# Attention edges of a graph kernel rebuilt: two plain gathers and a VectorE sum in place of an accumulating gather

## The chip, the cores and the metric

The kernel runs on one core of a Trainium2 chip. Time is device time of one launch in microseconds (us), the median of three runs; lower is better. A profiled execution, one single run, is where all rows below come from. Engines: TensorE (PE; its weight loads are PEld), VectorE (DVE), ScalarE (ACT), GpSimd (POOL), SyncE (SP).

## What is computed

A graph of 6,250 nodes and 206,250 edges sorted by destination passes through two message-passing layers with a normalisation after each. Each node has 160 numbers: 64 scalars and 32 vectors of three components. The change touches only the edge part of the first, the attention layer:

```python
msg_s = (s_n @ Ws_src)[src] + (s_n @ Ws_dst)[dst]
msg_v = einsum('ncx,cd->ndx', v_n, Wv_src)[src] + einsum(..., v_n, Wv_dst)[dst]
w1 = rbf @ W_rbf                                   # 16 -> 224 numbers per edge
m1_s, m1_v = _cg_tp(msg_s, msg_v, y0, y1, w1[...])  # products with y, dot, cross
a = leaky(m1_s @ W_alpha).reshape(e, H, AS_); a = sum(a * alpha_dot, -1)
val_s = m1_s @ Ws_val; val_v = einsum(..., m1_v, Wv_val)
val_v = val_v * sigmoid(val_s @ Wg)[..., None]; val_s = sigmoid(val_s)
m2_s, m2_v = _cg_tp(val_s, val_v, y0, y1, w2_...)   # a second set of products
h = concat(m2_s @ Ws_vlin, m2_v @ Wv_vlin)          # stored for the later stage
# softmax of a over each destination, weighted sum of h, then the second layer
```

`_cg_tp` multiplies scalars and vectors of an edge by y0 (one number) and y1 (three), and forms dot and cross products of the vectors with y1. All is fp32.

## The kernel before

The program is a chain of stages, each a block in which every engine has its own instruction list, with semaphores between them: node norm and tables (`attention_input`), the edges (`attention_edges`), softmax, aggregation, output, the second layer's edges (`conv_edges`) and output. Only `attention_edges` and the weight layout that it reads are changed.

`attention_edges` works in 404 steps (`SUPER`) of 512 edges: 128 partitions by 4 edges. Tables `tab_src` and `tab_dst` in DRAM hold the mapped nodes, 160 numbers each. For a step t:

- POOL issues four indirect DMAs from `tab_src` into `msg` (L466), one for each of the 4 columns of edges, and later, when these have landed, four from `tab_dst` with `compute_op=ALU.add` into the same tile (L474). The index columns stand in an SBUF tile `idx`. POOL's body m holds the first kind for t = m and the second for t = m-1; `msg` has eight buffers.
- DVE waits for the step's gathers and multiplies the vectors by three rotations of y1 (three instructions of L502, with y copied to PSUM first: `ya`, `yb`, `yc`; the third product `minus` lies in PSUM too), forms the cross product (L516, L517) and the dot (L531), and multiplies by the edge weights in PSUM (L535 to L544) into `first`. It does the same a second time for the gated values (L554 to L593), and also the last product and sum of the values (L584, L597) and the logits (L590, L603). L525 is the product from which PE makes the edge weights.
- PE makes the weights (L679, 4 matmuls), transposes `first` (L612) through two banks `b_t`, maps it (L629 to L631), transposes the second set (L621) through the same two banks, and maps that (L639 to L641). An fp32 matmul that is no transpose shows as two instructions.
- ACT copies each transposed bank to SBUF (L707, L711), applies relu and sigmoid to the maps (L700 to L702), scales the gated values by y0 (L763) and copies the values out (L717, L718).
- SP issues the direct loads (indices, y, `rin`) and the stores of `hout`.

The bodies are software pipelined by hand: in body m an engine works on several steps, `t = m + offset`, in a written order, each piece behind its semaphore waits. A wait on one piece holds all that is behind it on that engine. The first write of DVE's body m is for step m, PE's is for steps m-1, m-4 and m-3.

Of the kernel before, what the change touches and what calls it, by code (L numbers as in the profile page):

```python
# [21 lines left out]
ALU = mybir.AluOpType  # L22
# [5 lines left out]
P = 128  # L28
# [3 lines left out]
V3 = 3 * CV  # L32
# [16 lines left out]
    ("iota", 128, 128), ("wy", 64, WY), ("m1_0", 128, 200), ("m1_1", 128, 96), ("m1_2", 96, 96), ("val_t", 64, 128),  # L49
# [312 lines left out]
def attention_edges(nc, g):  # L362

    w, psum, banks, io = g["w"], g["psum"], g["banks"], g["io"]
    with ExitStack() as ctx:
# [6 lines left out]
        y_early = [sb(f"y_early{u}", [P, 4, 6]) for u in range(4)]  # L372
        y_late = [sb(f"y_late{u}", [P, 4, 6]) for u in range(4)]
        yy = [sb(f"yy{u}", [P, 4]) for u in range(2)]
        msg = [sb(f"msg{u}", [P, 4, C]) for u in range(8)]
        rin = [sb(f"rin{u}", [64, 512]) for u in range(4)]
        rbfy = [sb(f"rbfy{u}", [64, 256]) for u in range(2)]
        diag, plus = sb("diag", [P, 4, 3, CV]), sb("plus", [P, 4, 3, CV])
        cross, dot = sb("cross", [P, 4, 3, CV]), sb("dot", [P, 4, CV])
# [3 lines left out]
        gated = [spare[:, 1664 * u:1664 * u + 1664].rearrange("p (k b c) -> p k b c", k=4, c=CV) for u in range(4)]  # L383
        second = [sb(f"second{u}", [P, 4, 256]) for u in range(2)]
        scored, bent = sb("scored", [P, 4, 72]), sb("bent", [P, 4, CV])
        logit = [sb(f"logit{u}", [P, 16]) for u in range(2)]
        path2 = sb("path2", [P, 4, V3])
# [3 lines left out]
        second_t = [sb(f"second_t{b}", [P, 512]) for b in range(3)]  # L391
        idx_in, early_in, late_in, rin_in, gathered = ([sem(f"{x}{u}") for u in range(4)] for x in (
            "idx_in", "early_in", "late_in", "rin_in", "gathered"))
        fetched = [sem(f"fetched{u}") for u in range(2)]
# [3 lines left out]
        ya_done, yb_done, yc_done, spread, outer_done, cross_done, dot_done, first_done = (sem(x) for x in (  # L398
            "ya_done", "yb_done", "yc_done", "spread", "outer_done", "cross_done", "dot_done", "first_done"))
        gate_done, outer2_done, bent_done, rest_done, scored_done, logit_done, path2_done, values_done = (sem(x) for x in (  # L400
            "gate_done", "outer2_done", "bent_done", "rest_done", "scored_done", "logit_done", "path2_done", "values_done"))
# [7 lines left out]
        b_t, b_m = banks[2:4], psum[:, 4:6, :]  # L409
        b_h = banks[6].rearrange("p (k c) -> p k c", c=256)  # L410

        minus = banks[7][:, 0:384].rearrange("p (k x c) -> p k x c", k=4, x=3)
        ya = banks[7][:, 384:404].rearrange("p (k j) -> p k j", k=4)
        yb = banks[7][:, 404:424].rearrange("p (k j) -> p k j", k=4)
        yc = banks[7][:, 424:436].rearrange("p (k j) -> p k j", k=4)
        adot = banks[7][:, 436:508]
# [8 lines left out]
        with nc.Block() as block:  # L425
            @block.sync
            def _(sp):
                def body(m):
                    t = m + 4
# [4 lines left out]
                    if t.inside(SUPER):  # L434
                        wait(sp, yb_done, t.n - 3)
                        sp.dma_start(y_early[t.slot4][:, :, :].rearrange("p k j -> p (k j)"), io["ey6"][t.n])\
                            .then_inc(early_in[t.slot4], 16)
                    t = m + 5
                    if t.inside(SUPER):
                        wait(sp, gathered[t.slot4], 64 * t.quarter)  # L440
                        sp.dma_start(idx[t.slot4][:, :], io["eidx"][t.n]).then_inc(idx_in[t.slot4], 16)
                    t = m + -1
# [38 lines left out]
            def _(dve):  # L481
# [6 lines left out]
                def cyclic(y5, d):  # L488

                    return y5[:, :, d:d + 3].unsqueeze(3).to_broadcast(three)  # L490
# [1062 lines left out]
```

## Time and profile before

| what | value |
|---|---|
| median of 3 runs | 8650.68 us (8644.97 to 8659.24) |
| the profiled execution | 8657.29 us, span 8655.5 us |
| busy share PE / PEld | 85% / 72% |
| busy share DVE / ACT / POOL | 86% / 61% / 73% |
| attention edges, first gather to last | 110.24 to 5225.19 us |
| mean granted clock of TensorE | 0.928 |

The profiled execution is 6.6 us above the median. The busy shares are over the whole span; since the stages have different limits, the stage that is changed has to be read by itself. The stage takes about 5115 us of 8655. In the timeline views each line is the start, the duration, the engine and source line, what it writes and reads, and in brackets the idle time before it and what released it.

### The profile page before, as it was taken

What the parts mean: (1) busy time and instruction counts of PE and PEld (TensorE: products, weight loads), DVE (VectorE), ACT (ScalarE), POOL (GpSimd) and SP (SyncE); (2) the same over time, 40 slices, a digit from 0 to 9 for tenths busy, and PEclk for the clock granted to TensorE, in tenths of its full rate; (3) what the DMA queues carried; (4) which work ended last, traced back from release to release, by engine and by line L of the source; (5) the groups of instructions that cost most, each with busy time, mean ns of one, the idle gap of its engine ahead of it and who ended that gap; (6) DMA issues with size and microseconds to landing.
All of it is one profiled execution on the core that took longest, in us unless ns stands there. A gap on an engine that the chain in (4) does not pass through costs nothing. (4 is left out here: it accounts for less than half of the span.)

```text
span 8655.5 us, 200076 instructions
## 1 busy us (share of the span) xinstructions
PE 7364.3 (85%) x48227; PEld 6250.9 (72%) x48227; DVE 7436.2 (86%) x18662; ACT 5250.9 (61%) x17834; POOL 6308.5 (73%) x5500
## 2 busy tenths in 40 slices
PE   5888888888888888888888884999888888888888
PEld 4778878778888787887778874788655555555556
DVE  6777777777777777777777777999899999999999
ACT  3555555555555555555555553343677777777776
POOL 4888888888888888888888881676477777777773
PEclk7999998999999898999999997999999999999999
DMA  4444444444444444444444442786333333333332
GB/s 114 91 91 90 91 92 90 90 91 91 91 91 90 91 90 91 91 92 90 90 90 91 90 94 63 230 237 192 79 93 89 89 89 89 88 89 89 89 88 60
DMA packets 945179, 856.40 MB, mean 99 GB/s; under 512 B 413920, under 2 KB 752480, under 8 KB 944352
## 3 DMA queue, kind: packets, MB, share of 16 engines
q0 software_dynamic: 397056, 413.20, 26.1%
q1 hardware_dynamic: 547232, 436.34, 17.7%
q10 hardware_dynamic: 576, 4.01, 0.1%
q14 instruction: 282, 2.31, 0.1%
q8 instruction: 33, 0.54, 0.0%
HBM read 704.54 MB, written 148.44 MB: 99 GB/s over the span
## 5 line engine op out<-in xcount | busy, mean ns | idle before, releaser
L474 POOL DMA_INDIRECT ae_msg<-tab_dst,ae_idx x1616 | 2515.0, 1556 | 492.4 <-issue 449.2
L1228 POOL DMA_INDIRECT agg<-tab_conv,ce_idx x1808 | 1708.7, 945 | 789.5 <-issue 630.7
L466 POOL DMA_INDIRECT ae_msg<-tab_src,ae_idx x1616 | 1615.1, 999 | 562.5 <-issue 492.4
L1317 PE MATMUL psum<-ce_prod,ce_plain 128*128 128x384 f32 x3616 | 1539.7, 508 | 328.3 <-DVE ce_prod L1290 275.7
L711 ACT ACTIVATE ae_second_t<-psum 128x512 f32<-128x512 f32 x1212 | 732.6, 604 | 1235.1 <-PE psum L621 1231.6
L1302 ACT ACTIVATE ce_prod<-ce_raw,ce_y 128x64 f32<-128x64 f32 x5424 | 1464.4, 333 | 0.0
L502 DVE TENSOR_TENSOR ae_diag<-ae_msg,psum 128x384 f32<-128x384 f32 x404 | 224.0, 554 | 1008.6 <-DMA ae_msg<-tab_dst,ae_idx 1008.6
L1300 ACT ACTIVATE ce_prod<-ce_raw,ce_y 128x160 f32<-128x160 f32 x1808 | 752.7, 416 | 515.4 <-DVE ce_raw L1249 515.4
L1319 PEld LDWEIGHTS psum<-ce_prod,ce_plain 128*128 128x128 f32 x3616 | 687.6, 190 | 479.5 <-issue 1.4
L679 PE MATMUL psum<-pack_sb,ae_rbfy 32*128 32x224 f32 x3232 | 498.3, 431 | 613.1 <-DVE ae_first L544 602.4
L629 PE MATMUL psum<-pack_sb,ae_first_t 128*128 128x200 f32 x3232 | 968.5, 386 | 2.2 <-ACT ae_first_t L707 2.0
L1317 PEld LDWEIGHTS psum<-ce_prod,ce_plain 128*128 128x128 f32 x3616 | 547.0, 191 | 475.3 <-DVE ce_plain L1278 343.5
L679 PEld LDWEIGHTS psum<-pack_sb,ae_rbfy 32*128 32x128 f32 x3232 | 330.1, 212 | 697.5 <-issue 533.7
L639 PE MATMUL psum<-pack_sb,ae_second_t 128*128 128x96 f32 x3232 | 665.8, 288 | 108.7 <-ACT ae_second_t L711 103.6
L707 ACT ACTIVATE ae_first_t<-psum 128x512 f32<-128x512 f32 (+1 forms) x1212 | 692.6, 610 | 35.9 <-PE psum L612 35.5
L631 PE MATMUL psum<-pack_sb,ae_first_t 96*128 96x96 f32 x3232 | 708.7, 306 | 0.0
L934 POOL TENSOR_TENSOR ag_exval<-ag_val,ag_wide 128x384 f32<-128x384 f32 x452 | 438.2, 969 | 358.2 <-ACT ag_exval L952 194.3
L612 PE MATMUL psum<-pack_sb,ae_first 128*128 128x128 f32 (+1 forms) x4848 | 691.8, 281 | 0.3 <-ACT ae_first_t L707 0.3
L630 PEld LDWEIGHTS psum<-pack_sb,ae_first_t 128*128 128x128 f32 x3232 | 684.5, 219 | 0.1
L630 PE MATMUL psum<-pack_sb,ae_first_t 128*128 128x96 f32 x3232 | 651.9, 287 | 0.0
L639 PEld LDWEIGHTS psum<-pack_sb,ae_second_t 128*128 128x128 f32 x3232 | 487.3, 190 | 223.3 <-issue 150.2
L1319 PE MATMUL psum<-ce_prod,ce_plain 128*128 128x96 f32 x3616 | 646.8, 261 | 0.0
(214 smaller groups left out, 19212.7 us busy)
## 6 DMA issues: line engine op xcount, KB each, us to landing
ag_val<-h_dram SPq DMA_DIRECT2D x452, 320.0 KB, 3.4
h_dram<-ae_hout SPq DMA_DIRECT2D x404, 320.0 KB
agg<-in_query SPq DMA_DIRECT2D x452, 128.0 KB
ae_rin<-in_rin SPq DMA_DIRECT2D x404, 128.0 KB, 3.1
agg<-tab_conv,ce_idx POOLq DMA_INDIRECT x1808
ae_msg<-tab_src,ae_idx POOLq DMA_INDIRECT x1616
ae_msg<-tab_dst,ae_idx POOLq DMA_INDIRECT x1616, 3.6
ce_idx<-in_eidx SPq DMA_DIRECT2D x452, 4.0 KB
```

The lines of the kernel that those rows point to most:

```text
L466: pool.indirect_dma_start(msg[t.slot8][:, k, :], None, g["tab_src"], bass.IndirectOffsetOnAxis(ap=idx[t.slot4][:, k:k + 1], axis=0))\
L474: pool.indirect_dma_start(msg[t.slot8][:, k, :], None, g["tab_dst"], bass.IndirectOffsetOnAxis(ap=idx[t.slot4][:, 4 + k:5 + k], axis=0), c ...
L629: pe.matmul(b_m[:, i, 0:200], first_t[0][:, e], w("m1_0"), start=True, stop=False)
L630: pe.matmul(b_m[:, i, 200:296], first_t[1][:, e], w("m1_1"), start=False, stop=False)
L639: pe.matmul(b_h[:, i, 0:96], second_t[0][:, e], w("m2_0"), start=True, stop=False, skip_group_check=True)
L679: ins = pe.matmul(b_w[:, k, :], rbfy[t.slot][q:q + 32, e:e + P], w("wy")[q:q + 32, :], start=True, stop=True)
L711: act.activation(second_t[b][:, :], b_t[(b + 1) % 2][:, :], ACT.Copy).then_inc(kept2, 1)
L1228: pool.indirect_dma_start(node[t.slot8][:, k, :], None, g["tab_conv"], bass.IndirectOffsetOnAxis(ap=idx[t.slot8][:, k:k + 1], axis=0))\
L1300: act.activation(prod[t.slot][:, k, 0:160], raw[t.slot][:, k, 0:160], ACT.Identity, scale=y[t.slot8][:, k, 0:1])
L1302: ins = act.activation(prod[t.slot][:, k, 192 + 96 * x:256 + 96 * x], raw[t.slot][:, k, 160:WW], ACT.Identity, scale=y[t.slot8][:, k, x + ...
L1317: pe.matmul(b_a[t.slot], plain[t.slot4][:, k, :], prod[t.slot][:, k, 96:480], start=(k == 0), stop=False, skip_group_check=True)
L1319: ins = pe.matmul(b_a[t.slot][:, 96:384].rearrange("p (x c) -> p x c", x=3)[:, :, CS:96], plain[t.slot4][:, k, :], prod[t.slot][:, k, 0:96 ...
```

## The change

- **Gathers.** POOL issues eight plain indirect DMAs a step, four into `from_src` and four into `from_dst` (four buffers each), without accumulation and without a wait between them. DVE adds the two tiles into `work` (a 128x640 addition), one step ahead of its use.
- **y from SBUF.** The copies of y into PSUM go (three a step). SP loads y already rotated in three forms: 9, 11 and 3 numbers per edge. The three first products become one instruction of 128x1152 into `outer`; of the second set the products with y are one of 128x512 (`diag2`, four blocks, y and |y1|^2) and one of 128x768 (`pair2`). The dot's last addition (L593) becomes a fourth term of its reduction, and the former `bent` product is in `diag2`. The `minus` products and the constant `adot` move from PSUM to SBUF.
- **Edge weights.** `rbfy` becomes 128x128 in place of 64x256, `wy` is laid out with zeros so that 64 partitions serve one matmul of a pair; still four matmuls of 224 columns a step.
- **Order.** DVE's second part works on step m-3 and its last on m-6 (before m-2 and m-4). PE and ACT have a new written order; the bank pair `b_h` for the values is doubled (bank 7 is free now), the transposed second set has two buffers, ACT's two value copies per half become two per step, and its sigmoid of each half is two instructions in place of one. The loops of POOL and DVE hold 4 steps in place of 8.

On POOL, in the repeated loop of this stage, two steps before (L466 from `tab_src`, L474 the accumulating kind):

```order
L466 DMA ae_msg<-tab_src,ae_idx 128x160 x4
L471 ISA
L474 DMA ae_msg<-tab_dst,ae_idx 128x160 x4
L97 REGISTER_ALU
L466 DMA ae_msg<-tab_src,ae_idx 128x160 x4
L471 ISA
L474 DMA ae_msg<-tab_dst,ae_idx 128x160 x4
```

and one step and the start of the next after:

```order
L97 REGISTER_ALU [waits ae_idx_in1]
L466 DMA ae_from_src<-tab_src,ae_idx 128x160 [waits ae_summed]
L466 DMA ae_from_src<-tab_src,ae_idx 128x160 x3
L470 DMA ae_from_dst<-tab_dst,ae_idx 128x160 x4
L97 REGISTER_ALU [waits ae_idx_in2]
```

The wait for the landed source rows is gone, and the eight gathers of a step stand together behind the wait for DVE's addition of four steps earlier. On DVE, the first half of a body before:

```order
L502 TENSOR_TENSOR ae_diag<-ae_msg,psum 128x384 [waits ae_rest_done]
L502 TENSOR_TENSOR ae_plus<-ae_msg,psum 128x384
L502 TENSOR_TENSOR psum<-ae_msg,psum 128x384
L509 TENSOR_TENSOR agg<-ae_mapped,agg 128x4x4x32 [waits ae_outer2_done,ae_scaled]
L516 TENSOR_TENSOR ae_cross<-ae_plus,psum 128x4x2x32 [waits ae_first_done,ae_outer_done]
L517 TENSOR_TENSOR ae_cross<-ae_plus,psum 128x4x32
L522 COPY psum<-ae_y_early 128x20 [waits ae_outer_done,ae_early_in1]
L525 TENSOR_TENSOR ae_rbfy<-ae_rin 64x256 [waits ae_pe_weights,ae_rin_in1]
```

and after:

```order
L487 TENSOR_TENSOR agg<-ae_mapped,agg 128x4x128 [waits ae_outer2_done,ae_scaled,ae_mapped_kept]
L494 TENSOR_TENSOR ae_work<-ae_from_src,ae_from_dst 128x4x160 [waits ae_first_done,ae_gathered2]
L502 TENSOR_TENSOR ae_outer<-ae_work,ae_y_early 128x1152 [waits ae_dot_done,ae_cross_done,ae_summed]
L511 TENSOR_TENSOR agg<-agg,ae_y_mid 128x512 [waits ae_rest_done,ae_yy_kept,ae_gate_done]
L519 TENSOR_TENSOR ae_work<-ae_outer 128x4x2x32 [waits ae_first_done,ae_outer_done]
L520 TENSOR_TENSOR ae_work<-ae_outer 128x4x32
```

The gathers are now waited for by the addition, behind the gate product (L487, before L509), and no operand of these six is in PSUM (`agg` is an SBUF tile whose space the stage borrows). On PE, the first part of a body before, the loop's first `ae_first` being the step m-1 that DVE has just made:

```order
L612 MATMUL psum<-pack_sb,ae_first 128x128 x4
L652 ISA
L97 REGISTER_ALU
L639 MATMUL psum<-pack_sb,ae_second_t 128x96
L640 MATMUL psum<-pack_sb,ae_second_t 128x96
L641 MATMUL psum<-pack_sb,ae_second_t 128x96
```

and after:

```order
L600 MATMUL psum<-pack_sb,ae_second 128x128 x4
L97 REGISTER_ALU
L611 MATMUL psum<-pack_sb,ae_first_t 128x200
L612 MATMUL psum<-pack_sb,ae_first_t 128x96
L611 MATMUL psum<-pack_sb,ae_first_t 128x200
L612 MATMUL psum<-pack_sb,ae_first_t 128x96
```

The second set's transposes and the maps of step m-2, turned in the body before, stand first now; the transposes of `first` come later in the body.

```diff
-                        pool.wait_ge(idx_in[t.slot4], 16 * (t.quarter + 1))
-                        wait(pool, first_done, t.n - 7)
-                            pool.indirect_dma_start(msg[t.slot8][:, k, :], None, g["tab_src"], ...)
-                                .then_inc(fetched[t.slot], 16)
-                    t = m + -1
-                        pool.wait_ge(fetched[t.slot], 64 * (t.half + 1))
-                            pool.indirect_dma_start(msg[t.slot8][:, k, :], None, g["tab_dst"], ...,
-                                                    compute_op=ALU.add)
-                                .then_inc(gathered[t.slot4], 16)
+                def body(t):
+                    pool.wait_ge(idx_in[t.slot4], 16 * (t.quarter + 1))
+                    wait(pool, summed, t.n - 3)
+                    for k in range(4):
+                        pool.indirect_dma_start(from_src[t.slot4][:, k, :], None, g["tab_src"], ...)
+                            .then_inc(gathered[t.slot4], 16)
+                    for k in range(4):
+                        pool.indirect_dma_start(from_dst[t.slot4][:, k, :], None, g["tab_dst"], ...)
+                            .then_inc(gathered[t.slot4], 16)
...
+                    t = m + 1
+                        dve.wait_ge(gathered[t.slot4], 128 * (t.quarter + 1))
+                        wait(dve, first_done, t.n - 1)
+                        dve.tensor_tensor(work[t.slot][:, :, 0:C], from_src[t.slot4][:, :, :], from_dst[t.slot4][:, :, :], ALU.add)
+                            .then_inc(summed, 1)
...
-                        for d, out in enumerate((diag[:, :, :, :], plus[:, :, :, :], minus)):
-                            ins = dve.tensor_tensor(out, v, cyclic(ya, d), ALU.mult)
+                        dve.tensor_tensor(outer[:, :, :, :, :], comps(work[t.slot][:, :, CS:C]).unsqueeze(2).to_broadcast([P, 4, 3, 3, CV]),
+                                          y_early[t.slot4][:, :, :].rearrange("p k (d x) -> p k d x", d=3).unsqueeze(4)
+                                          .to_broadcast([P, 4, 3, 3, CV]), ALU.mult).then_inc(outer_done, 1)
...
-                        dve.tensor_copy(ya, y_early[t.slot4][:, :, 1:6]).then_inc(ya_done, 1)
-                        dve.tensor_copy(yb, y_early[t.slot4][:, :, 1:6]).then_inc(yb_done, 1)
-                        dve.tensor_copy(yc, y_late[t.slot4][:, :, 2:5]).then_inc(yc_done, 1)
...
-                        for d, out in enumerate((diag[:, :, 0:3, :], plus[:, :, :, :], minus)):
-                            dve.tensor_tensor(out, here[:, :, 0:6:2, :], cyclic(yb, d), ALU.mult)
+                        dve.tensor_tensor(diag2[:, :, :, :], here[:, :, 0:4, :],
+                                          y_mid[t.slot4][:, :, 1:5].unsqueeze(3).to_broadcast([P, 4, 4, CV]), ALU.mult)
...
+                        dve.tensor_tensor(pair2[:, :, :, :, :],
+                                          gated[t.slot4][:, :, 0:3, :].unsqueeze(2).to_broadcast([P, 4, 2, 3, CV]),
+                                          y_mid[t.slot4][:, :, 5:11].rearrange("p k (d x) -> p k d x", d=2).unsqueeze(4)
...
-                        dve.tensor_tensor(second[t.slot][:, :, 224:256], dot[:, :, :], bent[:, :, :], ALU.add).then_inc(bent_done, 1)
+                        dve.tensor_reduce(rest[:, :, 224:256], diag2[:, :, :, :].rearrange("p k x c -> p k c x"), AX, ALU.add)
```

## Rows read from the trace of the kernel before

**Rows 1.** Windows view, 1000 to 3000 us: busy time, clock, DMA share.

```profile
1000.00:3000.00 2000.00, 1735.00 (x12640) 1601.77 (x12640) 1592.65 (x4268) 1149.98 (x3476) 1614.78 (x1264) 0.90 0.45 91
```

**Rows 2.** Groups by line, 1000 to 3000 us: busy, mean ns, idle before.

```profile
L474 POOL DMA_INDIRECT ae_msg<-tab_dst,ae_idx x632 | 983.4, 1556 | 192.6 <-issue 174.0 <-DMA ae_msg<-tab_src,ae_idx 18.6
L466 POOL DMA_INDIRECT ae_msg<-tab_src,ae_idx x632 | 631.6, 999 | 192.7 <-issue 192.7
...
L711 ACT ACTIVATE ae_second_t<-psum 128x512 f32<-128x512 f32 x474 | 286.5, 604 | 486.6 <-PE psum L621 485.3
```

**Rows 3.** Waits view, same stretch: total, times, longest.

```profile
DVE ae_diag L502 <- DMA ae_msg<-tab_dst,ae_idx: 384.1, 158, 2.7
PE psum L679 <- DVE ae_first L544: 223.7, 115, 2.7
```

**Rows 4.** Timeline of DVE and POOL over part of one body.

```profile
2016.49 0.95 POOL L466 DMA_INDIRECT ae_msg<-tab_src,ae_idx  x1 [0.30 <-issue]
...
2016.31 0.55 DVE L502 TENSOR_TENSOR ae_plus<-ae_msg,psum 128x384 f32<-128x384 f32 x1
2016.78 0.56 DVE L502 TENSOR_TENSOR psum<-ae_msg,psum 128x384 f32<-128x384 f32 x1
2017.24 0.68 DVE L509 TENSOR_TENSOR agg<-ae_mapped,agg 128x512 f32<-128x512 f32 x1
2017.84 0.41 DVE L516 TENSOR_TENSOR ae_cross<-ae_plus,psum 128x256 f32<-128x256 f32 x1
2018.17 0.28 DVE L517 TENSOR_TENSOR ae_cross<-ae_plus,psum 128x128 f32<-128x128 f32 x1
2018.37 0.17 DVE L522 COPY psum<-ae_y_early 128x20 f32<-128x20 f32 x1
...
2018.79 0.59 DVE L531 TENSOR_REDUCE ae_dot<-ae_diag 128x128 f32<-128x384 f32 x1
2019.30 0.67 DVE L535 TENSOR_TENSOR ae_first<-psum,ae_msg 128x512 f32<-128x512 f32 x1
2019.90 0.54 DVE L538 TENSOR_TENSOR ae_first<-psum,ae_msg 128x384 f32<-128x384 f32 x1
```

**Rows 5.** Timeline at four places: a gather and the DVE instructions beside it.

```profile
980.15 1.00 POOL L466 DMA_INDIRECT ae_msg<-tab_src,ae_idx  x1 [0.30 <-issue]
...
979.65 0.69 DVE L509 TENSOR_TENSOR agg<-ae_mapped,agg 128x512 f32<-128x512 f32 x1
...
4032.19 1.41 POOL L466 DMA_INDIRECT ae_msg<-tab_src,ae_idx  x1 [0.30 <-issue]
...
4032.10 0.68 DVE L509 TENSOR_TENSOR agg<-ae_mapped,agg 128x512 f32<-128x512 f32 x1
...
241.38 1.35 POOL L466 DMA_INDIRECT ae_msg<-tab_src,ae_idx  x1 [0.30 <-issue]
...
241.30 0.55 DVE L597 TENSOR_TENSOR ae_hout<-ae_path,ae_values 128x384 f32<-128x384 f32 x1
...
5102.95 1.60 POOL L474 DMA_INDIRECT ae_msg<-tab_dst,ae_idx  x1 [0.30 <-issue]
...
5102.86 0.28 DVE L593 TENSOR_TENSOR ae_second<-ae_dot,ae_bent 128x128 f32<-128x128 f32 x1
5103.06 0.55 DVE L597 TENSOR_TENSOR ae_hout<-ae_path,ae_values 128x384 f32<-128x384 f32 x1
```

**Rows 6.** Timeline of PE over one step at full clock.

```profile
2008.71 0.60 PE L621 MATMUL psum<-pack_sb,ae_second 128*128 128x128 f32 x4
...
2013.61 0.46 PE L639 MATMUL psum<-pack_sb,ae_second_t 128*128 128x96 f32 x2 [0.33 <-ACT ae_second_t L711]
...
2018.81 0.60 PE L621 MATMUL psum<-pack_sb,ae_second 128*128 128x128 f32 x4
```

**Rows 7.** Timeline at the stage's end: last gather, first instruction of softmax.

```profile
5223.64 1.55 POOL L474 DMA_INDIRECT ae_msg<-tab_dst,ae_idx  x1 [0.30 <-issue]
...
5276.19 0.28 DVE L858 MEMSET sm_carry<- 4x260 f32 x1 [2.77 <-PEq L425]
```

More of the change, by code:

```diff
@@ L371, in attention_edges @@
         idx = [sb(f"idx{u}", [P, 8], I32) for u in range(4)]
[L372 to L379, printed above, removed]
+        y_early = [sb(f"y_early{u}", [P, 4, 9]) for u in range(4)]
+        y_mid = [sb(f"y_mid{u}", [P, 4, 11]) for u in range(4)]
+        y_late = [sb(f"y_late{u}", [P, 4, 3]) for u in range(4)]
+        from_src = [sb(f"from_src{u}", [P, 4, C]) for u in range(4)]
+        from_dst = [sb(f"from_dst{u}", [P, 4, C]) for u in range(4)]
+        rin = [sb(f"rin{u}", [P, 256]) for u in range(4)]
+        rbfy = [sb(f"rbfy{u}", [P, P]) for u in range(2)]
+        work = [sb(f"work{u}", [P, 4, C + V3]) for u in range(2)]
+        outer, pair2 = sb("outer", [P, 4, 3, 3, CV]), sb("pair2", [P, 4, 2, 3, CV])
         first = [sb(f"first{u}", [P, 4, 352]) for u in range(2)]
@@ L569, in body @@
-                    t = m + -2
-                    if t.inside(SUPER):
-                        rest = second[t.slot]
-                        dve.wait_ge(outer2_done, t.n + 1)
-                        wait(dve, pe_turned2, 3 * t.n - 3)
-                        dve.wait_ge(first_done, last(t.n + 3, 1))
-                        dve.tensor_tensor(gated[t.slot4][:, :, 9:12:2, :], plus[:, :, 0:2, :], minus[:, :, 1:3, :],
-                                          ALU.subtract)
-                        dve.tensor_tensor(rest[:, :, 0:CV], plus[:, :, 2, :], minus[:, :, 0, :], ALU.subtract)
-                        dve.tensor_reduce(dot[:, :, :], diag[:, :, :, :].rearrange("p k x c -> p k c x"), AX, ALU.add).then_inc(rest_done, 1)
@@ L604, in body @@
                             .then_inc(logit_done, 1)
-                loop(dve, body, -1, SUPER + 4, SUPER)
+                loop(dve, body, -2, SUPER + 6, SUPER, 4)
             @block.tensor
@@ L642, in values_of @@
-                    ins.then_inc(pe_values, 1)
-                def body(m):
+                    here = second_t[t.slot]
+                    pe.wait_ge(kept2, 3 * t.n + 3)
+                    wait(pe, values_kept, t.n)
+                    for k in (2 * half, 2 * half + 1):
+                        pe.matmul(b_h[:, k, 0:96], here[0][:, edges(k)], w("m2_0"), start=True, stop=False, skip_group_check=True)
+                        pe.matmul(b_h[:, k, 96:192], here[1][:, edges(k)], w("m2_1"), start=False, stop=False, skip_group_check=True)
+                        ins = pe.matmul(b_h[:, k, 32:P], here[2][:, edges(k)], w("m2_2"), start=False, stop=True, skip_group_check=True)
@@ L660, in body @@
[L660 to L672 removed]
+                        wait(pe, kept2, 3 * a.n + 3)
```

415 lines of the change are left out of this document (199 added, 216 removed).

## The prediction

> **What bounds the kernel now.** Start with the stage, not the page. DVE's 86% and PE's 85% are means over stages with different limits; the windows view of 2000 us inside the changed stage [rows 1] holds 158 steps (each has one L502 group, see the 158 waits in [rows 3]), so a step takes 2000/158 = 12.66 us. In it DVE is busy 1592.65/158 = 10.08 us, ACT 7.28, PE 10.98 at a granted clock of 0.90. None of them fills the step. POOL's busy time is 10.22, which looks no fuller. But the grouped rows [rows 2] show that each of its gathers has idle time ahead of it that is put down to "issue", 0.30 us each: 983.4 + 192.6 + 631.6 + 192.7 = 2000.3 us. That is the whole window. POOL works from one end to the other at preparing indirect DMAs, 4 x (0.999 + 0.305) + 4 x (1.556 + 0.305) = 12.66 us a step. The waits agree: DVE's largest is for the gathers, 384.1 us or 2.43 a step, and PE's largest is for DVE [rows 3], which was late for the same reason. **POOL's issue rate is the bound**, not the bytes: the DMA share is 0.45.
>
> **The change, part by part.**
>
> *Gathers.* The four accumulating gathers cost 0.557 more each than the plain ones. Eight plain ones would take 8 x 1.304 = 10.43 us, or 8 x (0.96 + 0.305) = 10.12 with an undisturbed gather, of which the trace has 0.95 and 1.00 [rows 4, 5]. That all eight cost the same, whatever the table, is my assumption; the end on the other side is 1.556 again for four of them, no gain.
>
> *What a gather waits for.* The 999 of [rows 2] hides something. At 4032.19 the same gather takes 1.41, at 980.15 it takes 1.00 [rows 5]. What differs is L509, a DVE product whose two inputs are both in SBUF: in the first case it runs until 4032.78 and the gather ends 0.82 later; in the second it ends at 980.34 and the gather 0.81 later. L597, also with two inputs in SBUF, does the same at 241.38 (1.35). Where DVE runs L502, with one input in PSUM, the gather beside it keeps its 0.95 [rows 4]. So I read: about 0.13 us after its start (0.95 less 0.82) a gather needs something that an instruction with two SBUF inputs holds to its end; in between and later it does not care. In before five of DVE's 27 instructions a body have two SBUF inputs (L509, L525, L557, L593, L597), since y and one product stand in PSUM. **After the change nearly all of them have two SBUF inputs.**
>
> *How much.* Lengths of DVE instructions from start to next start [rows 4]: 128 columns 0.20, 256 0.33, 384 0.47, 512 0.60, so about 0.00104 us a column over 0.07. With two SBUF inputs there will be, per step: the addition 640 columns 0.73, `outer` 1152 1.27, gate 0.60, `diag2` 0.60, cross 0.33 and 0.20, `rbfy` 0.20, `pair2` 768 0.87, path2 0.47, the two subtractions 0.33 and 0.20, scored 288 0.37, hout 0.47. A gather whose moment falls at random meets one of length d with chance d/T and then waits d/2: the mean wait is the sum of squares over 2T, 4.54/2T = 2.27/T. The step is then T = 8 x 1.265 + 8 x 2.27/T, which gives T = 11.7: 1.6 us of waits. The moments aren't random, since DVE follows the gathers at a fixed distance, so the waits of one pattern may be half or one and a half times that: T from 10.9 to 12.5. I take 11.7, the mean.
>
> *The Trainium skill on this.* "SBUF — State Buffer", section "Who interferes with whom", says that a DVE instruction with two SBUF inputs contends with a GpSimd instruction that reads SBUF, which [rows 5] bear out. The same section infers that `tensor_tensor` does not hold up descriptor generation; by that the waits would be zero, the second case below.
>
> *DVE.* Its body before is 10.08 us busy [rows 1]. Out go three products of 0.47 for one of 1.27 (-0.14), the second three and `bent`, 1.61, for 0.60 + 0.87 (-0.14), three copies of about 0.10 (-0.30), L593 (-0.20), a third of `rbfy` (-0.14); in come the addition (+0.73) and 128 more columns in a reduction (+0.13). That makes 10.0: no change, under T. If it were exposed it would cost nothing until T falls below 10.
>
> *TensorE.* 80 matmul instructions before, 80 after. At full clock one step goes from 2008.71 to 2018.81 with 0.33 of waiting: 9.77 us of work [rows 6]. At the mean clock of 0.90 that is 10.9, still under 11.7. The 64-row weights matmuls are taken as equal to the 32-row ones, being of the same columns.
>
> *ACT* has 7.28 of 12.66; two more sigmoids and two fewer copies change little. The new order removes waits such as PE's for DVE, 223.7 us in the window, and ACT's for PE, 486.6 [rows 2, 3]. They are **not on the path**: POOL never waits for them. Their removal is worth nothing by itself and is what allows T below 12.7, since handing over within a body would not fit. *SP* issues one small load more per step, queued behind other waits, four or five steps ahead of POOL's use: free.
>
> *Ends of the stage.* From last gather to softmax is 5276.19 - 5225.19 = 51 us [rows 7] with DVE's last piece on m-4; with m-6 two more bodies drain, each short of new work. I add 15 us, from 0 to 25.
>
> **Sum.** 404 x (12.66 - 11.7) = 388 us less, 15 more: 8657.3 - 373 = 8284 for the profiled execution, which stood 6.6 above the median. So **8278 us**. With T 10.9 to 12.5 the same sum gives 7955 to 8601.
>
> **Rivals.**
>
> *Gathers stay free of DVE (25%).* Their moments fall beside the PSUM reads and reductions (3.1 of 10 us), or the addition's place shifts the pattern. POOL then needs 10.1 to 10.4, and PE becomes the bound, 9.77 at full clock to 10.9 at 0.90: T = 10.6, 404 x 2.06 = 832 less, 7834 with the 15 and the 6.6. For it: half the rows of before show no wait. Against it: in before that is because the operands are in PSUM.
>
> *Nothing or worse by hand-overs (12%).* PE and ACT exchange six transposed banks through two PSUM banks. ACT's copy takes 0.604 [rows 2], PE waited 0.33 for one [rows 6]. If in the new order each of six is exposed by 0.5, PE's loop is 9.77 + 3.0 = 12.8 and T is 12.8: 8650.7 + 57 + 15 = 8720. It decides from an exposure of 0.48 on. Against it: each reuse of a bank has at least one group of four transposes or six maps in between now, and ACT has over 4 us a step free.
>
> *Slower by a held port (8%).* If DVE's instructions with two SBUF inputs, standing in a row, let POOL in only after the last, the lengths that count are the rows' sums: 0.60 + 0.73 + 1.27 + 0.60 + 0.33 + 0.20 = 3.73, then 1.54 and 1.37. Squares 18.2, T = 10.12 + 8 x 9.1/T, so T = 15.0, 404 x 2.34 = 945 more, about 9610. It beats before from a sum of squares of 8.0 on (T = 12.66). Against it stands one row: at 5102.95 a gather's moment fell in L593 with L597 right behind, and the gather took 1.60, only 0.06 more than its 1.54 [rows 5]. It got in between.
>
> **How the numbers follow.** Forecast 55% (T 10.9 to 12.5), free gathers 25%, hand-overs 12%, held port 8%. The first two are faster, and I split the third, one in four of it within 0.2% and the rest slower: faster 0.80, same 0.03, slower 0.17. A measurement of this kernel can tell about 0.2%, some 17 us. The range should leave out 20%: it reaches down to the free gathers with T = 10.45, 7775, and up to T = 12.5, 8600.
>
> **What would show it.** In the trace of after: POOL without a gap again, 8 gathers and idle "issue" summing to the step. The rows of L466 and L470 would have means of about 1.16 us (0.96 + 0.20) with single ones near 2.0 where `outer` holds them, and those at the same place in the step alike. If both means are 0.95 to 1.0, the rival is right, and POOL then shows a wait for `summed` or PE no idle time. DVE's wait at L494 for the gathers should be about 1.7 us a step and the largest. If it is gone and L591 or L600 wait for ACT, it is the hand-overs. L470 at 1.5 would say that accumulation was not what made the gather long. PE's idle time per step at full clock near 1.9 us, with the clock as now. The stages behind should not move.

## The result and the profile after

The changed kernel takes **8858.08 us** in the median (8848.14 to 8864.00, four runs) against 8649.54 us for the kernel before beside it: ratio **1.0238, 95% interval 1.0221 to 1.0256**. It is slower by 2.4%. The prediction said 8278 us, 4.3% faster, with a range from 7775 to 8600: the wrong sign, and outside the range. The profiled execution took 8848.14 us, its span 8846.3 us.

The windows view over the stretch of [rows 1]:

```profile
1000.00:3000.00 2000.00, 1660.69 (x12150) 1537.15 (x12152) 1560.03 (x3038) 1107.38 (x3339) 1629.35 (x1217) 0.89 0.35 89
```

Every engine's busy time fell except POOL's. The waits view of the same stretch (compare [rows 3]) names 152 steps, so a step takes 2000/152 = 13.16 us instead of 12.66:

```profile
DVE ae_work L494 <- DMA ae_from_dst<-tab_dst,ae_idx: 440.0, 152, 3.3
ACT ae_first_t L685 <- PE psum L591: 298.4, 254, 3.8
...
PE psum L672 <- DVE ae_first L536: 173.3, 102, 2.4
```

DVE waits 440.0/152 = 2.89 us a step for the gathers, more than before. The groups by line (compare [rows 2]) show why:

```profile
L470 POOL DMA_INDIRECT ae_from_dst<-tab_dst,ae_idx x609 | 911.7, 1497 | 185.5 <-issue 185.5
L466 POOL DMA_INDIRECT ae_from_src<-tab_src,ae_idx x608 | 719.7, 1184 | 185.3 <-issue 185.3
...
L565 DVE TENSOR_REDUCE ae_second<-agg 128x128 f32<-128x512 f32 x151 | 154.9, 1026 | 0.0
```

911.7 + 185.5 + 719.7 + 185.3 = 2002.2: POOL is still without a gap, still the bound. But its plain gathers have means of 1.497 and 1.184 us, 1.34 together, where I had said 1.16. The timeline tells which ones are long. DVE and POOL in the second half of a body:

```profile
2014.37 0.94 DVE L548 TENSOR_TENSOR ae_pair<-agg,ae_y_mid 128x768 f32<-128x768 f32 x1
2015.24 0.54 DVE L557 TENSOR_TENSOR agg<-ae_values,ae_y_late 128x384 f32<-128x384 f32 x1
2015.71 1.02 DVE L565 TENSOR_REDUCE ae_second<-agg 128x128 f32<-128x512 f32 x1
2016.65 0.41 DVE L567 TENSOR_TENSOR agg<-ae_pair 128x256 f32<-128x256 f32 x1
2016.99 0.28 DVE L569 TENSOR_TENSOR ae_second<-ae_pair 128x128 f32<-128x128 f32 x1
2017.19 0.45 DVE L571 TENSOR_TENSOR agg<-ae_mapped,pack_sb 128x288 f32<-128x288 f32 x1
2017.56 0.55 DVE L576 TENSOR_TENSOR ae_hout<-agg,ae_values 128x384 f32<-128x384 f32 x1
2018.03 0.44 DVE L582 TENSOR_REDUCE ae_logit<-agg 128x16 f32<-128x288 f32 x1
...
2014.50 2.10 POOL L470 DMA_INDIRECT ae_from_dst<-tab_dst,ae_idx  x1 [0.30 <-issue]
2016.90 2.02 POOL L470 DMA_INDIRECT ae_from_dst<-tab_dst,ae_idx  x1 [0.30 <-issue]
2019.23 0.95 POOL L466 DMA_INDIRECT ae_from_src<-tab_src,ae_idx  x1 [0.30 <-issue]
```

The gather of 2014.50 ends at 2016.60, 0.82 before that is 2015.78: the end of L557, not of L548, beside which it started. It was **held over two instructions**. The one of 2016.90 comes 0.12 us later, at 2017.02, into the row L567, L569, L571, L576, and ends 0.81 after L576's end at 2018.11: held to the end of the row. A third is held beside the largest product, but only to that instruction's own end (2036.16, the gather ends at 2036.98), although L511 behind it also reads SBUF twice:

```profile
2034.90 2.08 POOL L466 DMA_INDIRECT ae_from_src<-tab_src,ae_idx  x1 [0.30 <-issue]
...
2034.81 1.35 DVE L502 TENSOR_TENSOR ae_outer<-ae_work,ae_y_early 128x1152 f32<-128x1152 f32 x1
2036.08 0.69 DVE L511 TENSOR_TENSOR agg<-agg,ae_y_mid 128x512 f32<-128x512 f32 x1
```

From 1000 to 5000 us there are 304 steps. For each gather I took the DVE instruction that ended 0.82 us ahead of its end: 302 were held from L548 to the end of L557 (mean 2.10 us), 301 from the row of L567 to the end of L576 (2.01), 276 from L502 to its end (1.99), and nearly all others took 0.945. In most of the other steps the gather asks within 0.15 us of L502's start. It then gets in (27 of 27, at most 1.02 us), and it is L502 that can grow, by up to 0.07 us over its usual 1.35. The gather of 2009.49 asks at 2009.61 and takes 0.95; L502 beside it takes 1.42:

```profile
2009.46 1.42 DVE L502 TENSOR_TENSOR ae_outer<-ae_work,ae_y_early 128x1152 f32<-128x1152 f32 x1
```

So a step is 8 x (0.945 + 0.305) = 10.00 us, and 1.15 + 1.07 + 1.04 of waits (the last in nine steps of ten): 13.2. The waits don't spread. A held gather is let go at a row's end, the next one asks 0.82 + 0.305 + 0.12 = 1.25 us later, and with L565 in between that moment lies in the next row, each step anew.

### The profile page after: what moved, and what is told of

The parts are those of the page before. It is cut to its first block and busy times, and to the rows that moved or that the text cites. A ratio compares the mean times of both kernels' runs of the same rounds, so it can differ in the third digit from the quotient of the medians.

```text
span 8846.3 us, 196332 instructions
## 1 busy us (share of the span) xinstructions
PE 7338.7 (83%) x48227; PEld 6246.1 (71%) x48227; DVE 7493.9 (85%) x15833; ACT 5258.1 (59%) x17834; POOL 6502.7 (74%) x5500
## 5 line engine op out<-in xcount | busy, mean ns | idle before, releaser
L470 POOL DMA_INDIRECT ae_from_dst<-tab_dst,ae_idx x1616 | 2407.4, 1490 | 492.3 <-issue 492.3
L466 POOL DMA_INDIRECT ae_from_src<-tab_src,ae_idx x1616 | 1913.3, 1184 | 560.1 <-issue 492.4
L494 DVE TENSOR_TENSOR ae_work<-ae_from_src,ae_from_dst 128x640 f32<-128x640 f32 x404 | 333.4, 825 | 1191.8 <-DMA ae_from_dst<-tab_dst,ae_idx 1191.8
L600 PE MATMUL psum<-pack_sb,ae_second 128*128 128x128 f32 x3232 | 646.9, 335 | 448.3 <-DVE ae_second L569 430.2
L600 PEld LDWEIGHTS psum<-pack_sb,ae_second 128*128 128x128 f32 x3232 | 467.1, 177 | 563.2 <-ACT ae_first_t L685 507.9
L672 PE MATMUL psum<-pack_sb,ae_rbfy 64*128 64x224 f32 x3232 | 451.5, 398 | 491.5 <-DVE ae_first L536 482.8
L591 PE MATMUL psum<-pack_sb,ae_first 128*128 128x128 f32 (+1 forms) x4848 | 781.4, 286 | 0.0
L672 PEld LDWEIGHTS psum<-pack_sb,ae_rbfy 64*128 64x128 f32 x3232 | 300.5, 195 | 574.6 <-issue 463.4
L591 PEld LDWEIGHTS psum<-pack_sb,ae_first 128*128 128x128 f32 (+1 forms) x4848 | 557.8, 145 | 130.1 <-issue 97.2
L689 ACT ACTIVATE ae_second_t<-psum 128x512 f32<-128x512 f32 x606 | 366.8, 606 | 469.2 <-PE psum L600 469.1
```

Of the source, the lines that this page charges most:

```text
L466: pool.indirect_dma_start(from_src[t.slot4][:, k, :], None, g["tab_src"], bass.IndirectOffsetOnAxis(ap=idx[t.slot4][:, k:k + 1], axis=0))\
L470: pool.indirect_dma_start(from_dst[t.slot4][:, k, :], None, g["tab_dst"], bass.IndirectOffsetOnAxis(ap=idx[t.slot4][:, 4 + k:5 + k], axis=0))\
L591: ins = pe.transpose(b_t[(b + 1) % 2][0:rows, P * k:P * k + P], first[t.slot][:, k, lo:lo + rows], w("ident"))
L600: ins = pe.transpose(b_t[b % 2][:, P * k:P * k + P], what, w("ident"))
L672: ins = pe.matmul(b_w[:, k, :], rbfy[t.slot][q:q + CS, :], w("wy")[q:q + CS, at:at + WY], start=True, stop=True)
```

## The experiments

Each ratio is against runs of the kernel before beside it.

**1. The five small operands in PSUM.** The kernel after, with the forms of y and the attention vector copied to PSUM, so that `outer`, `diag2`, `pair2`, path2 and `scored` have one SBUF input each. To make room the value map goes through one bank in two halves.

```
-  y_early[t.slot4][:, :, :].rearrange(...)        # outer; likewise diag2, pair2, path2
+  ya[t.slot].rearrange(...)                       # a tile in PSUM bank 7
+  dve.tensor_copy(ya[t.slot], y_early[t.slot4][:, :, :]).then_inc(y_done, 1)   # also ym, yl
```

> The changed kernel with y (three small DVE copies a step) and adot back in PSUM, and for that the values in one PSUM bank again, copied out by halves. Plain gathers, DVE's sum and the new order stay. Theory (a gather waits until the last of a row of VectorE instructions with two SBUF inputs has ended): L548, L557, L502 and L571 no longer hold it, the gathers come down from 1.34 us to about 0.95 to 1.05, POOL needs 8 x 1.3 = 10.4 us a step and the time is 8858 - 404 x (13.15 - 10.6) = 7830. Rival (the gathers are slow because eight plain ones in a row fill something on the DMA side): gathers stay at 1.34, time about 8850. Rival (the new order of PE and ACT sets the step): gathers short but POOL waits for DVE's sum, time above 8500.

Measured: 7757.88 us, ratio **0.8968 (0.8953 to 0.8983)**. Its gathers in the groups by line from 1000 to 3000 us, and then the windows view of the same stretch:

```profile
L476 POOL DMA_INDIRECT ae_from_src<-tab_src,ae_idx x765 | 808.7, 1057 | 233.2 <-issue 233.2
L480 POOL DMA_INDIRECT ae_from_dst<-tab_dst,ae_idx x767 | 725.4, 946 | 233.7 <-issue 233.7
```

```profile
1000.00:3000.00 2000.00, 1849.14 (x15309) 1715.48 (x15309) 2000.00 (x4404) 1416.30 (x4596) 1533.43 (x1532) 1.00 0.43 112
```

Seven of eight gathers take 0.945; the eighth is held by the gate product (1.39 us in the mean). The step is 2000/191.5 = 10.44 us: 10.00 us of gathers and 0.45 of that hold. DVE is busy throughout, and POOL's rows fill the window too (808.7 + 233.2 + 725.4 + 233.7 = 2001.0 us); experiment 11 asks which of them sets the pace. PE and ACT kept the new order and carried it.

**2. The control.** The same kernel with the same copies, but into an SBUF tile.

```
-  ya = [banks[7][:, 36 * u:36 + 36 * u]...
+  y_copy = sb("y_copy", [P, 248]);  ya = [y_copy[:, 36 * u:36 + 36 * u]...     # also ym, yl, adot
```

> The control to y_in_psum: the same instructions, the same halves of the value map, the same three copies of y a step and the copy of the attention vector, but the copies go to an SBUF tile, so the five products have two SBUF inputs again. Theory (what the PSUM operands gave is that gathers need not wait): gathers at a mean of 1.3 to 1.4 us again, 12.9 to 13.4 us a step, 8750 to 8960 us. Rival (the gain of y_in_psum came from the value map's halves and ScalarE's order): 7760 us as there.

Measured: 8897.48 us, 1.0292 (1.0275 to 1.0309). Its gathers in the same view:

```profile
L481 POOL DMA_INDIRECT ae_from_dst<-tab_dst,ae_idx x600 | 910.9, 1518 | 182.8 <-issue 182.8
L477 POOL DMA_INDIRECT ae_from_src<-tab_src,ae_idx x604 | 722.9, 1197 | 184.2 <-issue 184.2
```

The bank halves and the copies gave nothing by themselves (8897 us against the 8858 of the kernel after). **Where five small operands lie makes a difference of 1140 us.**

**3. Only two of the five in PSUM**, path2's y and the attention vector; the three large products still read SBUF twice. This cuts the rows and leaves their longest members.

```
-  yl, adot = slices of y_copy
+  yl, adot = slices of banks[7]
```

> y_copies_in_sbuf with two of the five small operands in PSUM, path2's y and the attention vector; the three large products (outer, diag2, pair2) still read SBUF twice. It cuts the rows rather than their longest instructions. Theory (a gather is held to the end of the whole row): the gather beside pair2 ends at pair2's end (wait 0.7 us for 1.2), the next falls beside the reduction and is free, one is held beside the last sum for some 0.3 us, one beside outer for 1.0: 10.0 + 0.7 + 0.3 + 1.0 = 12.0 us, 12.0 to 12.6 us with one more hold, 8400 to 8640 us, 8450 taken. Rival (what counts is the length of the large products alone): no better than y_copies_in_sbuf, 8900 us.

Measured: 8393.10 us, 0.9702 (0.9686 to 0.9718), 7 us below the theory's range. Its gathers in the same view:

```profile
L481 POOL DMA_INDIRECT ae_from_dst<-tab_dst,ae_idx x665 | 798.8, 1201 | 202.6 <-issue 202.6
L477 POOL DMA_INDIRECT ae_from_src<-tab_src,ae_idx x664 | 797.5, 1201 | 202.5 <-issue 202.5
```

The step is 2000/166 = 12.05 us. The gather beside `pair2` now takes 1.70 and ends 0.82 us after `pair2` itself, in all of some 330 steps from 1000 to 5000 us; the next is free; one beside the last sum takes 1.22; the one beside `outer` 1.98: 10.00 + 0.75 + 0.28 + 1.04 = 12.07. Cutting the rows gives back 504 us of the 1140.

**4. The reduction moved between `pair2` and path2**, so that the first row is cut without PSUM.

```
   pair2 (L548)
+  dve.tensor_reduce(rest[:, :, 224:256], diag2...)   # with its waits
   path2 (was L557)
-  dve.tensor_reduce(rest[:, :, 224:256], diag2...)
```

> The changed kernel with one VectorE instruction moved: the reduction L565 (one input) stands between L548 and L557 instead of after L557. Theory (a row holds to its end): a gather that begins beside L548 takes 1.63 us instead of 2.10, since the row now ends with L548; the step falls by 0.3 to 0.5 us unless the pattern shifts into another row, time 8660 to 8860. Rival (POOL is let in at the end of each instruction and something else made it 2.10): 2.10 as before and 8858.

Measured: 8871.46 us, 1.0251 (1.0234 to 1.0268), no gain: above the theory's 8660 to 8860, although the trace shows its mechanism. The timeline of DVE and POOL:

```profile
1999.25 0.95 DVE L548 TENSOR_TENSOR ae_pair<-agg,ae_y_mid 128x768 f32<-128x768 f32 x1
2000.12 1.03 DVE L555 TENSOR_REDUCE ae_second<-agg 128x128 f32<-128x512 f32 x1
2001.06 0.55 DVE L561 TENSOR_TENSOR agg<-ae_values,ae_y_late 128x384 f32<-128x384 f32 x1
...
2002.43 0.55 DVE L577 TENSOR_TENSOR ae_hout<-agg,ae_values 128x384 f32<-128x384 f32 x1
...
1999.39 1.62 POOL L470 DMA_INDIRECT ae_from_dst<-tab_dst,ae_idx  x1 [0.30 <-issue]
2001.32 2.49 POOL L470 DMA_INDIRECT ae_from_dst<-tab_dst,ae_idx  x1 [0.30 <-issue]
```

The first gather is let in at L548's end and wins its 0.47 us, as expected. The next meets the row, now five long (L561 to L577), and lasts 2.49 us, 1.54 of them held. What counts is the pattern as a whole: a cut row only moves the meeting.

**5. The gathers alone.** The kernel before, with eight plain gathers and one addition by DVE; its y stays in PSUM.

```
-  pool.indirect_dma_start(msg[t.slot8][:, k, :], None, g["tab_dst"], ..., compute_op=ALU.add)
+  pool.indirect_dma_start(msg[4 + t.slot4][:, k, :], None, g["tab_dst"], ...)
+  dve.tensor_tensor(msg[t.slot4], msg[t.slot4], msg[4 + t.slot4], ALU.add)
```

> The kernel before with one part of the change alone: eight plain gathers a step, and DVE's sum in place, one step ahead. y stays in PSUM, the old order of PE, ACT and DVE stays. Theory (two-SBUF instructions hold the gathers): only the sum is a new one of these, gathers 0.95 to 1.1 us, POOL 10.3 us, and DVE with 10.5 + 0.75 = 11.2 us becomes the bound: 8650 - 404 x (12.66 - 11.3) = 8100. Rival (plain gathers in a row are slow by themselves): gathers at 1.34, step 13.1, time 8850.

Measured: 8041.77 us, **0.9295 (0.9279 to 0.9310)**. Its gathers have means of 1050 and 948 ns, and POOL now waits for DVE, by the waits view:

```profile
POOL ae_msg L464 <- DVE ae_first L537: 116.6, 68, 2.8
```

**6. The rest of the change alone.** The kernel after, with its order and its operands in SBUF, but with the accumulating gathers of before; DVE's addition stays, its second input held at zero.

```
-  pool.indirect_dma_start(from_dst[t.slot4][:, k, :], None, g["tab_dst"], ...)
+  pool.indirect_dma_start(from_src[t.slot4][:, k, :], None, g["tab_dst"], ..., compute_op=ALU.add)
```

> The kernel after with GpSimd's old body: src gathers plain, dst gathers of the step before added onto them, the second input of VectorE's sum held at zero (so VectorE's stream stays). It prices the new order without the cheaper gathers. Theory (gathers of a locked pattern held by VectorE's rows of two-SBUF instructions): 8 x 0.305 + 4 x 0.945 + 4 x 1.54 = 12.4 us, and two or three holds of 1.0 to 1.15 us on top, less what falls inside an accumulating gather's own longer time: 14 to 15.5 us a step, 9200 to 9800 us, 9500 taken. Rival (an accumulating gather hides the hold in its 0.6 us of extra time, the order costs nothing): 12.4 to 12.8 us, 8550 to 8700.

Measured: 9346.55 us, 1.0815 (1.0797 to 1.0833). The mean gathers are 1.788 and 1.217: 4 x (1.788 + 0.305) + 4 x (1.217 + 0.305) = 14.46 us a step. The groups by line:

```profile
L476 POOL DMA_INDIRECT ae_from_src<-tab_dst,ae_idx x554 | 990.7, 1788 | 168.7 <-issue 131.0 <-DMA ae_from_src<-tab_src,ae_idx 37.7
L468 POOL DMA_INDIRECT ae_from_src<-tab_src,ae_idx x554 | 674.2, 1217 | 169.0 <-issue 169.0
```

With 5 this makes a table of two parts: neither 8650, plain gathers 8042, the rest of the change 9347, both 8858. **The gathers are worth about 490 to 610 us, and the rest costs about 700 to 820.** DVE's addition is in 5 and in 6, so its own cost is not separated.

**7. One constant of the kernel before from SBUF.** L590 then reads SBUF twice, with L593 and L597 behind it.

```
-  dve.tensor_tensor(scored[...], mapped[...], adot.unsqueeze(1)..., ALU.mult)
+  dve.tensor_tensor(scored[...], mapped[...], w("adot").unsqueeze(1)..., ALU.mult)
```

> The kernel before with one operand moved: the constant of L590 is read from SBUF instead of PSUM, so that L590, L593 and L597 are a row of three instructions with two SBUF inputs. In the profile before, the last accumulating gather began beside L590 and took 1.54 us. Theory with the row held to its end: it takes about 2.3 us (until L597 ends), and the step grows by up to 0.8 us, time 8750 to 8970. Theory with POOL let in after each instruction: 1.75 us, time 8650 to 8740. Rival (operands do not matter): 1.54 us and 8650.

Measured: 8725.42 us, 1.0085 (1.0068 to 1.0102): one constant, 75 us. The timeline at one place:

```profile
1999.20 0.46 DVE L590 TENSOR_TENSOR ae_scored<-ae_mapped,pack_sb 128x288 f32<-128x288 f32 x1
1999.28 1.79 POOL L474 DMA_INDIRECT ae_msg<-tab_dst,ae_idx  x1 [0.30 <-issue]
1999.57 0.29 DVE L593 TENSOR_TENSOR ae_second<-ae_dot,ae_bent 128x128 f32<-128x128 f32 x1
1999.77 0.56 DVE L597 TENSOR_TENSOR ae_hout<-ae_path,ae_values 128x384 f32<-128x384 f32 x1
```

The gather asks at 1999.40 and has 1.54 - 0.12 = 1.42 us left once it is let in; it ends at 2001.07, so it was let in at 1999.65, L590's end, with two more such instructions behind. So it went for all 321 gathers that asked in L590 between 300 and 5000 us. In the kernel before the row is open, as my one row said. In the kernel after it is closed. Two small measurements ask what differs.

**8. Rows by themselves.** DVE repeats one row of instructions while POOL issues gathers; the kernel's own work is left out.

```
+  for r in range(REPS):
+      for x in row: product of this kind with two SBUF inputs
+      two copies inside PSUM, 64 to 448 columns
```

> Not the computation: after the input stage, sixteen short cases in which GpSimd issues 64 plain gathers without a pause while VectorE repeats one row of instructions, then two copies inside PSUM of varying length; its output is only the input nodes. It shows where a waiting gather is let in. By 'after each instruction' (my prediction's rule) a gather that falls into the pair's first instruction with two SBUF inputs ends 0.82 us behind that instruction's end, in each of the pairs: pair2+path2, outer+diag2, outer+path2, pair2+diag2, scored+path2, scored+hout. By 'to the end of the row' it ends 0.82 us behind the second one's end in all of them. By what the kernel after showed, mixed: to the row's end in pair2+path2 and scored+hout, at the first one's end in outer+diag2. One instruction with one SBUF input (a reduction, a copy, a multiplication by a constant) or with one input in PSUM: 0.945 us throughout by both. The time of the whole says nothing.

Gathers that fell into the first instruction: `pair2`+path2, four let in at its end in passes 3 to 8, and all 33 from pass 11 on held to path2's end; `outer`+path2, 48 of 48 held (up to 2.50 us); `outer`+`diag2`, 34 of 34 let in between. The last pair never held a gather to its second instruction's end, the other two nearly always. Among the other pairs `pair2`+`diag2` held 33 and let 6 in between, `scored`+path2 7 and 3, `scored`+hout 9 and none. By itself, a reduction 1.01 us long holds none of 64 gathers; a plain copy within SBUF, with one input, does hold some. The timeline at these two places:

```profile
1296.23 1.01 DVE L213 TENSOR_REDUCE agg<-agg 128x128 f32<-128x512 f32 x1
1296.66 0.95 POOL L259 DMA_INDIRECT pr_got<-tab_src,pr_idx  x1 [0.30 <-issue]
...
1383.96 0.43 DVE L216 COPY pr_flat<-agg 128x512 f32<-128x512 f32 x1
1383.99 1.22 POOL L259 DMA_INDIRECT pr_got<-tab_src,pr_idx  x1 [0.30 <-issue]
```

**9. The same after an idle moment**, where DVE first waits for its own last copy.

```
+  dve.wait_ge(done, count)      # the copy right ahead: DVE stands idle for a moment
   the row
```

> Not the computation: rows_alone again with 96 passes and 128 gathers a case and eight cases: pair2+path2; the same where VectorE first waits for its own last copy and so stands idle for a moment; the same with one more wait, already met, between the two; outer+diag2 plain and after the idle moment; outer+path2 with a met wait between and after the idle moment; pair2+diag2 with three met waits between. It asks what lets a gather in between two instructions. If it is how far VectorE's queue is filled ahead: let in at the first one's end in all passes behind an idle moment, held to the second one's end in nearly all others, whatever the pair. If it is the pair's own shapes: outer+diag2 always let in, the others always held, idle or not. If it is the waits that stand between: let in where a wait was put between. In rows_alone pair2+path2 was let in in the first six passes and held in all later ones, which speaks for the first.

The timeline of `pair2` (L168) and path2 (L173), first without and then with the idle moment:

```profile
205.79 0.94 DVE L168 TENSOR_TENSOR pr_pair<-agg,pr_y 128x768 f32<-128x768 f32 x1
206.06 1.96 POOL L251 DMA_INDIRECT pr_got<-tab_src,pr_idx  x1 [0.30 <-issue]
206.65 0.54 DVE L173 TENSOR_TENSOR agg<-pr_values,pr_y 128x384 f32<-128x384 f32 x1
...
511.11 0.96 DVE L168 TENSOR_TENSOR pr_pair<-agg,pr_y 128x768 f32<-128x768 f32 x1
511.59 1.30 POOL L251 DMA_INDIRECT pr_got<-tab_src,pr_idx  x1 [0.30 <-issue]
511.99 0.55 DVE L173 TENSOR_TENSOR agg<-pr_values,pr_y 128x384 f32<-128x384 f32 x1
```

Without it 66 of 69 gathers were held to path2's end; with it 40 of 40 were let in at `pair2`'s, as were 59 of 59 and 64 of 64 for `outer`+`diag2` and `outer`+path2. Waits that were already met, put in between, changed nothing for `pair2` (66 held of 71, and 66 of 72 with three waits and `diag2`). So **a row right behind an idle moment is open**, and one in a long unbroken run is mostly closed. It fits the kernel after, where L502 comes second behind DVE's wait of 2.89 us and the closed rows start 5.6 and 7.9 us behind that wait. It fits the kernel before too. There DVE stands idle for 0.10 us between L557 and L563, 2.1 us ahead of the row of L593 in [rows 5]:

```profile
5100.38 0.28 DVE L557 TENSOR_TENSOR ae_bent<-agg,ae_yy 128x128 f32<-128x128 f32 x1
5100.76 0.18 DVE L563 COPY psum<-ae_y_early 128x20 f32<-128x20 f32 x1
```

It isn't all of it. In 8 `pair2`+path2 was still open 14 us behind DVE's last idle moment. `outer`+`diag2` stayed open without any (68 of 68), and `outer`+path2 was closed in 8 and, with a met wait between, open in 9 (75 of 75). What decides there is left open.

**10 and 11. Can `y_in_psum` be improved?** DVE is busy throughout there, and its reduction of four terms takes 0.96 us. Two ways to replace it:

```
-  dve.tensor_reduce(rest[:, :, 224:256], diag2[:, :, :, :]...)
+  dve.tensor_tensor(diag2[:, :, 0:2, :], diag2[:, :, 0:2, :], diag2[:, :, 2:4, :], ALU.add)   # 10
+  dve.tensor_tensor(rest[:, :, 224:256], diag2[:, :, 0, :], diag2[:, :, 1, :], ALU.add)
```

```
+  dve.tensor_reduce(part, diag2[:, :, 0:3, :]...)                # 11: part lies in PSUM
+  dve.tensor_tensor(rest[:, :, 224:256], part, diag2[:, :, 3, :], ALU.add)
```

> y_in_psum, where VectorE is busy throughout (10.44 us), with the reduction of four terms (0.96 us from start to start) replaced by two additions (about 0.34 and 0.20 us), the first ahead of the pair product, the second between the two differences. Theory (VectorE is the bound there, GpSimd's own 10.0 us lie just below): VectorE 10.03 us, GpSimd 10.0 us and one or two holds of 0.2 to 0.45 us: 10.15 to 10.5 us a step, 7690 us taken (7620 to 7790). Rival (the two additions with both inputs in SBUF make rows that hold a gather each for 0.5 to 0.7 us): 10.8 us and more, 7900.

> y_in_psum with its four-term reduction cut into a reduction of three terms into PSUM (0.50 us from start to start by the other three-term reduction) and an addition of the fourth term to it (PSUM and SBUF, about 0.20 us) between the two differences. Unlike y_in_psum_adds it adds no instruction with two SBUF inputs. Theory (there the rows gave back what VectorE had won): VectorE 10.44 - 0.94 + 0.70 = 10.2 us, GpSimd 10.0 us and the holds of the sum, the gate or the differences that happen to be met, 0.2 to 0.5 us: 10.2 to 10.5 us a step, 7690 us taken (7650 to 7780). Rival (VectorE's time isn't the bound of y_in_psum, or the pattern falls onto more holders as soon as VectorE has slack): 7760 to 7930 us.

Measured: 7926.66 us, 0.9171 (0.9155 to 0.9186), for the first, the rival's number; 7733.30 us, **0.8949 (0.8931 to 0.8966)**, for the second. The first did take DVE down to 1860.28/184.25 = 10.10 us a step, but its step is 2000/184.25 = 10.86, by its groups:

```profile
L476 POOL DMA_INDIRECT ae_from_src<-tab_src,ae_idx x737 | 787.4, 1068 | 224.5 <-issue 224.5
L480 POOL DMA_INDIRECT ae_from_dst<-tab_dst,ae_idx x737 | 765.0, 1038 | 224.5 <-issue 224.5
```

The holds have grown from 0.45 us a step to 0.86, more than DVE's 0.34 us are worth. Only 0.20 of the 0.86 falls to the first addition and to the row with the second. The rest falls to instructions with two SBUF inputs that were there before: the last sum of the values (0.32 us), which held no gather in `y_in_psum`, the addition of the gathered tiles (0.24) and the gate product (0.10). So the additions cost less by their own holds than by what the gathers now meet elsewhere. One hold beside the last sum, L601, in the timeline:

```profile
1005.47 0.56 DVE L601 TENSOR_TENSOR ae_hout<-agg,ae_values 128x384 f32<-128x384 f32 x1
1005.51 1.35 POOL L476 DMA_INDIRECT ae_from_src<-tab_src,ae_idx  x1 [0.30 <-issue]
```

The second adds no instruction with two SBUF inputs; its gathers have 1006 and 946 ns and its step is 2000/195.3 = 10.24. The gather beside the gate product takes 1.19 us in it where it took 1.39: DVE's body is shorter by some 0.2 us, and the hold and the step with it. That speaks for DVE as the bound of both kernels, with a hold that follows its pace. Its interval overlaps that of `y_in_psum`, so it is not shown to be better. Both of these two take over 10% less time than the kernel before and the kernel after.

## Why the prediction was wrong

**Right: the bound.** POOL's issue time bounds the stage before and after; its rows fill the window both times. That shorter waits of PE and ACT are worth nothing by themselves fits this, but no run changes their order alone.

**Right: what a plain gather costs**, 0.945 + 0.305 us from either table. Undisturbed, eight make 10.0 us; experiment 5 shows the gain, with the y in PSUM that the old DVE body has.

**Right: what a gather waits for**, an instruction with two SBUF inputs, 0.12 us in; between experiments 1, 2 and 3, and in 7, nothing changes but the memory in which a small operand lies. The Trainium skill ("SBUF — State Buffer", section "Who interferes with whom") infers that `tensor_tensor` does not hold up descriptor generation. By these rows it does hold up the instruction with which GpSimd issues a gather, 2.10 us for 0.945. Whether the part that waits is the generation itself or something ahead of it is not shown; the last 0.82 us run beside such an instruction without a delay. What the Trainium skill says in the same section of reductions on this chip, which never contend, and of copies, which may, agrees with experiment 8 (0.95 beside the one, 1.22 beside the other).

**Wrong: "It got in between."** This is the step that failed: the term for the gathers' waits, 1.6 us a step, which measured 3.2. I took the sum of the squares of single instructions, 4.54, because one row showed a gather let in between L593 and L597. In the kernel after two of the three places are closed rows: 1.15 where L548 alone would have held for 0.69, and 1.07. Let in after each instruction, the pattern would be about what experiment 3 shows, a gather held 0.75, one 0.28 and one 1.04, a step of 12.05 us and not far from my 11.7. The rest, 13.16 against 12.05, is rows. 404 x (13.16 - 11.7) = 590 us, which is the miss: 8858 - 8278 = 580. With experiment 3 standing in for open rows, an estimate, about 450 us of it are the closed rows and about 140 the mean over random moments, where the gathers meet the same instructions each step.

**Rivals.** The held port, at 8%, was nearest in kind, and its size was too high: T = 15.0 from random moments over rows of 3.73, 1.54 and 1.37 us. The long first row is open, and five of eight gathers miss every holder, so 3.2 us of waits and not 4.9. Free gathers (25%) is not what happened, though experiment 1 shows its price: T = 10.44 for 10.6, 7758 us for 7834. The hand-overs (12%) are refuted by the same run: PE and ACT keep a step of 10.44 us in the new order.

**Chance.** The evidence against the held port was one row, with two instructions of 0.28 and 0.55 us, 2.1 us behind an idle moment of DVE; the new body puts two and then four together, 5.6 and 7.9 us behind DVE's wait. A rule read at one place was carried to others that differ in this, whether or not this is what closed them. 8% was too little for it.

**Sizes off the path.** The reduction of four terms was put at 0.13 us more than that of three; it takes 0.94 us from start to start (2015.71 to 2016.65) against 0.51 in [rows 4]: 0.43 more. DVE is 1560.03/152 = 10.26 us a step, not 10.0. Hidden here, it is what experiments 10 and 11 go after. PE's 1660.69/152 = 10.93 us at a granted clock of 0.89 is the 10.9 of the prediction. The drain: from the last gather's end to softmax it is now

```profile
5411.98 2.02 POOL L470 DMA_INDIRECT ae_from_dst<-tab_dst,ae_idx  x1 [0.30 <-issue]
...
5471.75 0.28 DVE L836 MEMSET sm_carry<- 4x260 f32 x1 [2.79 <-PEq L422]
```

57.8 us for 51 [rows 7], 7 more and not 15. From there to the end it is 3374.6 us against 3379.3: the stages behind did not move, as said.

## What to carry to other kernels

Where GpSimd's indirect DMAs are the bound, count on DVE's side not its busy time but its instructions with two SBUF inputs, and how they stand in a row; five small operands kept in PSUM (three copies of about 0.1 us a step) were worth 1140 us here. Gathers issued back to back lock onto a pattern: lay the two timelines over each other, step the gather's next request forward from each release, and price the rows it meets, instead of a mean over random moments. And a rule that rests on one row should be given a larger rival, above all where the change makes what surrounded that row different.

## What the runs showed of the hardware

- A gather on GpSimd takes 0.945 us of its time plus 0.305 us before it; the accumulating kind 1.54. About 0.12 us after its start DVE may hold it; once let in, it runs 0.82 us whatever DVE does. A gather that asked less than 0.15 us after the start of the 128x1152 product got in, and the product took up to 1.42 us in place of 1.35.
- DVE holds it with products and sums with two SBUF inputs, and with copies and multiplications by a constant within SBUF (512 columns in 0.33 us, gathers up to 1.23 and 1.30 us). It does not with reductions (64 of 64 gathers at 0.94 to 0.95), nor with a sum that has one input in PSUM (64 of 64 at 0.94 to 0.955).
- The hold can last over a row of instructions (a gather of 2.49 us over five), and right behind an idle moment of DVE it ended with the first instruction (163 of 163). What else opens a row was not found.
- A reduction over four terms of 128x512 took 0.92 to 0.95 us from start to start, over three terms of 128x384 0.50.
- TensorE's mean granted clock rose with the pace: 0.89 at 13.16 us a step, 0.96 at 12.05, 1.00 at 10.44.
